# The mix stage of a vision tower: steps reordered, layer normalisation written by ScalarE from PSUM

## What was changed

- `z` is made one turn earlier, at the end of ScalarE's turn (tile `c + 2` in place of `c + 1`); the copy of its scale and offset columns on VectorE goes with it. The pipeline begins one turn earlier.
- On TensorE the grouping matmuls for the token lists stand between the output projection and the residual matmuls of the turn, and no longer behind both. On VectorE the list entries (`ids`, `first_row`) stand ahead of the statistics.
- VectorE no longer writes `y` from PSUM; it makes one column, minus mean times reciprocal deviation. ScalarE reads the sum in PSUM twice, with scale and offset columns, and writes `h1` and then `y`. Before it copied `y` to `h1`. The store of `y`, the reuse of the PSUM buffer and of `rstd` wait on the new semaphore `y_normed`.

```diff
-        bn, mv, rstd = sb("bn", [P, 6]), sb("mv", [P, 2]), sb("rstd", [P, 2])
+        bn, mv, rstd = sb("bn", [P, 6]), sb("mv", [P, 2]), sb("rstd", [P, 3])
...
+        y_normed = sem("y_normed")
...
-        FIRST, LAST, RAMP = -1, TILES + 2, 5
+        FIRST, LAST, RAMP = -2, TILES + 2, 6
... sync: store
-                    sp.wait_ge(s_ln, n * LN + LN)
+                    sp.wait_ge(y_normed, n + 1)
... gpsimd
                         pool.wait_ge(s_ln, n * LN + 3)
+                        if not (first and c < 1):
+                            pool.wait_ge(y_normed, n)
                         nc.gpsimd.tensor_tensor(rstd[:, 1:2], rstd[:, 0:1], cst("minus_half"), ALU.pow).then_inc(rooted, 1)
... vector
-                    if t := tile(base, c, 1):
+                    if t := tile(base, c, 2):
                         n, par, late = t
                         q = Steps(s_z)
...
-                    if t := tile(base, c, 0):
-                        n, par, _ = t
-                        q = Steps(s_ln)
-                        q.start = n * LN
-                        dve.wait_ge(joined, n + 1)
-                        do(q, V_.bn_stats(bn[:], pA[:, par]), alone=True)
-                        do(q, V_.bn_aggr(mv[:], bn[:]))
-                        do(q, V_.tensor_scalar(rstd[:, 0:1], mv[:, 1:2], EPS, None, ALU.add), False)
                     if t := tile(base, c, -3):
                         n, par, late = t
                         q = Steps(s_ids)
...
+                    if t := tile(base, c, 0):
+                        n, par, _ = t
+                        q = Steps(s_ln)
+                        q.start = n * LN
+                        dve.wait_ge(joined, n + 1)
+                        do(q, V_.bn_stats(bn[:], pA[:, par]), alone=True)
+                        do(q, V_.bn_aggr(mv[:], bn[:]))
+                        do(q, V_.tensor_scalar(rstd[:, 0:1], mv[:, 1:2], EPS, None, ALU.add), False)
                     if t := tile(base, c, -2):
                         n, par, late = t
                         q = Steps(s_rk)
...
                         dve.wait_ge(rooted, n + 1)
-                        do(q, V_.tensor_scalar(y[:, bass.ds(n, 1)].rearrange("p o n -> p (o n)"), pA[:, par], mv[:, 0:1], rstd[:, 1:2],
-                                               ALU.subtract, ALU.mult), False)
+                        do(q, V_.scalar_tensor_tensor(rstd[:, 2:3], mv[:, 0:1], -1.0, rstd[:, 1:2], ALU.mult, ALU.mult), False)
... scalar
                         act.wait_ge(s_ln, n * LN + LN)
                         if not (first and c < 2):
                             act.wait_ge(h1_turned, n)
-                        A_.activation(h1[:], y[:, bass.ds(n, 1)].rearrange("p o n -> p (o n)"), ACT.Copy).then_inc(h1_kept, 1)
+                        A_.activation(h1[:], pA[:, par], ACT.Identity, scale=rstd[:, 1:2], bias=rstd[:, 2:3]).then_inc(h1_kept, 1)
+                        A_.activation(y[:, bass.ds(n, 1)].rearrange("p o n -> p (o n)"), pA[:, par], ACT.Identity,
+                                      scale=rstd[:, 1:2], bias=rstd[:, 2:3]).then_inc(y_normed, 1)
...
                     if t := tile(base, c, 1):
-                        n, par, late = t
-                        act.wait_ge(s_z, n * Z + Z)
-                        if not (first and c < 0):
-                            act.wait_ge(z_turned, n)
-                        yt = y[:, bass.ds(n, 1)].rearrange("p o n -> p (o n)")
-                        for f in range(2):
-                            half = slice(f * 256, (f + 1) * 256)
-                            ins = A_.activation(z[:, half], yt[:, half], ACT.Identity, scale=abn[:, par, 0, f:f + 1], bias=abn[:, par, 1, f:f + 1])
-                        ins.then_inc(z_made, 1)
                         residual(*t)
+                        n, _, _ = t
                         act.wait_ge(z_turned, n + 1)
...
                         A_.activation(interT[:], pI[:, 0:P], ACT.Copy).then_inc(i_taken, 1)
+                    if t := tile(base, c, 2):
+                        n, par, _ = t
+                        act.wait_ge(s_z, n * Z + Z)
+                        if not (first and c < -1):
+                            act.wait_ge(z_turned, n)
+                        yt = y[:, bass.ds(n, 1)].rearrange("p o n -> p (o n)")
+                        for f in range(2):
+                            half = slice(f * 256, (f + 1) * 256)
+                            ins = A_.activation(z[:, half], yt[:, half], ACT.Identity, scale=abn[:, par, 0, f:f + 1], bias=abn[:, par, 1, f:f + 1])
+                        ins.then_inc(z_made, 1)
... tensor
                         if late:
-                            pe.wait_ge(s_ln, (n - 1) * LN)
+                            pe.wait_ge(y_normed, n - 1)
                         for j in range(FCH):
                             T_.matmul(pA[:, par], zT[:, j], Wo[:, j], start=(j == 0), stop=False, skip_group_check=True)
-                        for j in range(FCH):
-                            ins = T_.matmul(pA[:, par, j * P:(j + 1) * P], hs[:, par, j], ident, start=False, stop=True, skip_group_check=True)
-                        ins.then_inc(joined, 1)
                     if t := tile(base, c, -3):
...
                         ins.then_inc(grouped, 1)
+                    if t := tile(base, c, 0):
+                        n, par, _ = t
+                        for j in range(FCH):
+                            ins = T_.matmul(pA[:, par, j * P:(j + 1) * P], hs[:, par, j], ident, start=False, stop=True, skip_group_check=True)
+                        ins.then_inc(joined, 1)
```

More of the change, by code:

```diff
@@ L1056, in step @@
                     if t := tile(base, c, -1):
-                        n, _, _ = t
+                        n, par, _ = t
                         act.wait_ge(s_ln, n * LN + LN)
```

## What the kernel has to compute

```python
def _layernorm(x, axis=-1, eps=1e-05):
    m = jnp.mean(x, axis=axis, keepdims=True)
    v = jnp.var(x, axis=axis, keepdims=True)
    return (x - m) / jnp.sqrt(v + eps)

# end of attention: group norm, gamma and beta, output projection
y = (yn * (1.0 - INIT_LAMBDA)).reshape(b, s, e)
return y @ wo.T

# experts: route, shared expert
logits = x @ gate_w.T
topv, topi = jax.lax.top_k(logits, TOP_K)
rw = jax.nn.softmax(topv, axis=-1)
...
sh_inter = jax.nn.silu(x @ sh_gate_w.T) * (x @ sh_up_w.T)
sh_out = sh_inter @ sh_down_w.T
sh_g = jax.nn.sigmoid(x @ sh_gate1_w.T)
out = out + sh_g * sh_out

# the whole
h = _L0_tok_ref(x, ..., 512)
h = _layernorm(h + _L0_attn_ref(h, ...), axis=-1)
h = _layernorm(h + _L0_ffn_ref(h, ...), axis=-1)
```

## Where the time went without the edit

| what | before |
|---|---|
| median of 3 runs | 1524.64 us (1514.97 to 1531.59) |
| profiled execution, its time | 1523.17 us |
| its span in the trace | 1521.1 us |
| mean granted TensorE clock over the span | 0.921 |
| busy share of the span: TensorE, VectorE, ScalarE, GpSimd | 80%, 61%, 46%, 37% |
| from 752.3 to 794.0 us of the span, in the mix loop (41.70 us): TensorE busy | 38.11 us |
| the same stretch: VectorE busy | 34.96 us |
| the same stretch: ScalarE busy | 16.46 us |
| the same stretch: granted TensorE clock | 1.00 |

### Its profile

The page is one execution under the profiler, slowest core; times in us unless marked ns, Lnnn a source line. Parts: engine busy times, 40 slices in busy tenths (PEclk is TensorE's granted clock), DMA queues, the critical chain, the costliest instruction groups (busy, mean ns, idle before and its releaser), DMA issues. The chain is left out here.

```text
span 1521.1 us, 31565 instructions
## 1 busy us (share of the span) xinstructions
PE 1210.0 (80%) x7526; PEld 844.5 (56%) x7527; DVE 932.7 (61%) x2207; ACT 695.7 (46%) x2113; POOL 556.0 (37%) x573
## 2 busy tenths in 40 slices
PE   0154778888887888749999569999999999997565
PEld 0144546555655655535555347777777777775222
DVE  7996168777886888745888813333333333333587
ACT  3274157666775777743343113333333333332333
POOL 0395312221221222010111146666666666665000
PEclk9987889898998999659999769999999999999798
DMA  4001584655464656120000057877777677774995
GB/s 103 1 0 53 121 147 85 117 108 109 99 125 89 111 113 124 16 68 29 25 30 25 17 198 238 280 255 260 253 266 272 235 231 236 265 249 156 385 393 215
DMA packets 77553, 231.98 MB, mean 153 GB/s; under 512 B 15440, under 2 KB 16337, under 8 KB 75154
## 3 DMA queue, kind: packets, MB, share of 16 engines
q1 hardware_dynamic: 50642, 152.58, 36.8%
q0 software_dynamic: 26816, 78.29, 15.3%
HBM read 245.68 MB, written 68.22 MB: 206 GB/s over the span
## 5 line engine op out<-in xcount | busy, mean ns | idle before, releaser
L1521 PE MATMUL d_pG<-d_W,d_XT 128*128 x1280 | 304.8, 381 | 0.0
L607 ACT ACTIVATE b_E<-b_pS,b_negmax 128x256 f32<-128x256 f32 x512 | 236.1, 475 | 135.1 <-DVE b_negmax L529 134.5
L1521 PEld LDWEIGHTS d_pG<-d_W,d_XT 128*128 128x128 f32 x1280 | 232.1, 191 | 25.4 <-issue 0.2
L1351 DVE SCALAR_TENSOR_TENSOR d_inter<-d_ex,d_pG 128x128 f32<-128x128 f32 x160 | 46.2, 289 | 315.0 <-ACT d_ex L1472 315.0
L529 DVE TENSOR_REDUCE b_negmax<-b_pS 128x2 f32<-128x512 f32 x256 | 172.4, 674 | 85.2 <-PE b_pS L676 81.5
L1390 POOL DMA_INDIRECT d_X<-h,d_sourcec x168 | 163.5, 973 | 123.2 <-DVE d_Y L1359 87.3
L1399 POOL DMA_INDIRECT choices<-d_Y,d_destc x160 | 162.9, 1018 | 59.3 <-issue 52.6
L1535 PE MATMUL d_pY<-d_W,d_interT 128*128 x320 | 164.3, 595 | 3.3 <-issue 2.8
L490 POOL TENSOR_TENSOR b_mul<-b_mul 128x256 f32<-128x256 f32 x32 | 23.3, 728 | 331.4 <-DVE b_mul L525 331.4
L1472 ACT ACTIVATE d_ex<-d_pG 128x128 f32<-128x128 f32 x160 | 44.4, 278 | 183.1 <-PE d_pG L1521 183.1
L552 DVE SCALAR_TENSOR_TENSOR b_D<-b_E,b_mixw 128x256 f32<-128x256 f32 x256 | 122.3, 519 | 5.1
(11 more groups left out here) (263 smaller groups left out, 2137.8 us busy)
## 6 DMA issues: line engine op xcount, KB each, us to landing
d_W<-in_w_experts SPq DMA_DIRECT2D x160, 768.0 KB
b_qk<-qk_parts SPq DMA_DIRECT2D x256, 128.0 KB, 4.6
e_G<-choices SPq DMA_DIRECT2D x16, 2048.0 KB, 10.9
qk_parts<-b_split SPq DMA_DIRECT2D x32, 512.0 KB, 3.2
h<-y SPq DMA_DIRECT2D x16, 256.0 KB, 2.0
out<-e_o SPq DMA_DIRECT2D x16, 256.0 KB, 10.1
d_X<-h,d_sourcec POOLq DMA_INDIRECT x168, 4.0
choices<-d_Y,d_destc POOLq DMA_INDIRECT x160, 4.2
```

Source lines behind the costliest of these rows:

```text
L607: ins = A_.activation(E[:, j % 2, g, s], pS[:, j % 2, g, s], ACT.Exp, bias=negmax[:, j % 2, g, s:s + 1], accum_out=sums[:, j % 2, g, s:s + 1])
L1521: ins = T_.matmul(pG[:, u % 2, 0:2 * INTER], XT[:, u % 2, j * P:(j + 1) * P], W[:, bass.ds(at, 1), j * 2 * INTER:(j + 1) * 2 * INTER].rear ...
```

## Forecast, written ahead of the run

The mix loop was taken to run through VectorE, with TensorE the limit afterwards. 0.88 us in some 13 turns (11.4 us) plus 1.5 us drain gave 13 us, forecast 1512 us, range 1504 to 1524.

## Measured

The edit saved 1.4% of the run time.

| what | before | after |
|---|---|---|
| median | 1525.81 us (4 runs, 1514.97 to 1531.59) | 1503.2 us (4 runs, 1492.72 to 1509.21) |
| ratio | | 0.9855, 95% interval 0.9816 to 0.9894 |
| span of the profiled execution | 1521.1 us | 1498.6 us |
| one turn in the mix loop, mean | 10.70 us | 9.62 us |

The account below looks back on a forecast made before the run.

Parts of the forecast that it names:

- Which loop, and which engine becomes the limit: Mix loop: today's 10.66 us turn runs through VectorE; afterwards TensorE limits at 9.8 us, VectorE's own work about 9.1 us.
- the prediction's sum: VectorE's own work per mix tile: 10.66 - 0.86 - 0.66 = about 9.1 us, taking off the counts wait and pass saving.
- The size of a wait: TensorE in the mix loop: waits for c_z (5.4 us) and c_first_row (3.4 us) over ten tiles, 0.88 us a tile.
- The mix term of the sum: Mix stage: 0.88 us in some 13 full turns, 11.4 us, plus perhaps 1.5 us in the drain; 13 us.
- the drain: End of the mix stage: shorter VectorE chain leads directly to the last tile's transposes, perhaps 1.5 us gained.
- The credit for the early z: TensorE in the mix loop: z made a turn earlier is ready for its transposes, removing 5.4 us over ten tiles.
- The rival: Mix turn: ACT's two passes and the earlier grouping add VectorE waits, 11.1 us, 1531 us total; over 1% slower: 0.07.

## Looking back

### Why the time fell by 22.6 us and not by 13

**The main cause.** In the loop of the kernel before, VectorE waited for other engines only once a turn, 0.86 us for TensorE's counts (the matmuls that count each expert's tokens so far). The counts waited for the list entries, and these stood behind the normalisation statistics in VectorE's order. So a turn was all of VectorE's work plus that wait. Moving the list entries ahead of the statistics, and the grouping, whose result they read, ahead of the residual matmuls, with nothing else, lets the statistics run while TensorE counts: VectorE's wait fell to 0.26 us a turn, and the turn from 10.70 to 10.12 us. What then remains is taken by either of the other two parts of the change: with `z` made a turn earlier as well the turn is 9.76 us, with the normalisation written by ScalarE instead 9.61 us, and with all three 9.62 us. The normalisation alone, in the old order, gave 10.43 us; the early `z` in the old order was not tried. Over the 15 turns from the first tile's ranks to the last's, the whole change took 155.9 to 141.7 us: 14.2 us.

**Which loop, and which engine becomes the limit: right.** The prediction said that the old turn ran through VectorE, that TensorE would limit the new one, and that VectorE's saving would not all count. After the change TensorE's matmuls in the loop wait for nothing, and VectorE waits for TensorE's grouping (1.7 us in nine turns). With the 0.81 us pass put back on VectorE and the new order kept, VectorE was the limit at 9.76 us, close to the 10.66 - 0.86 = 9.80 us of the prediction's sum before the pass comes off. So beside the new order, the early `z` included, the shorter VectorE turn is worth 0.14 us a turn.

**The size of a wait: too small.** The new turn was forecast at 9.8 us, by taking TensorE's idle entries in the profile from 10.66: 5.4 us in ten turns for `z` and 3.4 us for the list entries, 0.88 us a turn. The turn fell by 1.08 us, to 9.62. An idle entry counts from the modelled end of the matmul ahead, and the next matmul of an unbroken stream starts before that end. The start-to-start distances around the two waits fell by 0.67 and 0.42 us in a turn where the entries said 0.60 and 0.26. The mix term of the sum, 11.4 us for the turns and 1.5 us for the drain (the last turns, in which the pipeline runs empty), 12.9 us together, measured 14.2 us: the first twelve turns gave 12.5 us, 1.05 us each, and the last three 28.47 - 26.81 = 1.66 us. That the drain came out near its forecast is in part luck: the last turn took 8.61 us in the kernel before at a mean granted clock of 0.84, and 9.99 us at 0.67 in a kernel with the same mix code.

**The credit for the early z: wrong.** The prediction put 0.54 us a turn down to z being made a turn earlier. With z back at its old place and the rest of the change kept, the turn was 9.61 us, and the kernel took 1498.65 us where the kernel before took 1520.12. The two idle entries were priced as separate terms, and they were two places where the engines of one loop met: with nothing but the normalisation moved to ScalarE, TensorE's matmuls no longer waited for z, and their wait for the list entries had grown, from 3.4 us in ten turns to 5.6 us in nine. That the grouping, now ahead of the residual, puts z's readers later, and the shorter VectorE turn puts z's columns earlier, fits these runs.

**The part outside the mix stage: missing.** The sum ended with the mix stage and put nothing on what lies behind it. This is the largest term that it lacked. From the last tile's ranks to the first expert matmul the changed kernel takes 29.5 us and not 33.8: 4.3 us. The cause is the length of GpSimd's program. In the kernel before a load of instructions fell right ahead of the first gather, while the first expert weights were being loaded, and the gather started 3.64 us after the engine's last work; after the change it starts after 0.85 us, and no such load falls near it. Seven increments without use, added to GpSimd's program of the kernel before, gave 0.84 us, with the mix loop unchanged, and 29.1 us for the whole stretch. The change adds seven instructions there by its new waits. Of the 4.3 us 2.8 are this wait. Another 1.4 lie between the first gather and the first expert matmul, where TensorE waited 1.67 us for the rows of the second gather and waits 0.37 us after the change; the three kernels with the old length take 7.1 to 8.5 us for that, the four longer ones 5.7 or 5.8 us, and why the second gather's rows come sooner stays open. The Trainium skill states the mechanism of the load ("Runtime: NRT & Kernel Launch", section "Instruction fetch mechanics"): an engine's program is fetched in blocks, the next while the current one runs, so that crossing a boundary is mostly hidden. These traces agree that a load belongs to a place in the program, as seven instructions moved it, and differ on the hiding: here 2.8 us were not hidden.

**What is left.** The mix stage and this stretch make 18.5 us, inside the 16 to 28 us of the interval. Of the rest, 1.2 us lie ahead of the first tile's ranks, where the first projection took 5.24 us and not 6.54 us, with a mean granted clock of 0.61 and not 0.56 from 668 to 690 us. Kernels with and without the change show 24.7 to 26.3 us for that stretch, so it isn't the change. The last 3.1 us lie behind the first expert matmul. The three kernels with the old length of GpSimd's program take 623.3 to 623.6 us there, the four with the longer one 620.5 to 622.5 us, and the kernel before with nothing but the seven instructions added 622.5 us. The cause stays open. The stages ahead of the mix, the same in all seven kernels, let the first columns for z start between 675.0 and 687.5 us, so single runs differ by more than these remainders.

**The range.** It ended at 1504 us, 0.8 us above the median of 1503.2 us, and the four runs spread from 1492.72 to 1509.21 us. With 14.2 us for the mix and 4.3 us for the stretch behind it the same sum would have said 1506 us. The rival, a slower turn by ScalarE's two passes ahead of the tanh and by the grouping ahead of the residual, did not come: the two passes took 0.78 and 0.77 us, the tanh started as the second one ended, and VectorE had no wait for it.

### What to carry to other kernels

When two nearly full engines wait for each other in every turn, follow the loop that the waits close before pricing them one by one: look for the step that stands behind another only by the order of writing, and move that one first. Here that step alone gave 0.58 of 1.08 us a turn, and the other two parts replaced each other. Price a wait on TensorE by the distance between starts, with the same pair of groups elsewhere as the measure, not by the idle entry alone. When the gain is larger than the stage that was changed, cut both traces at common instructions, and look at idle time put down to "issue" (the engine waited for nothing that the profile shows) with an instruction load in it: a few instructions more can move it, as they did here for 4.3 us.

### What the runs showed of the hardware

- Seven more instructions on GpSimd moved a load of instructions and took the idle time ahead of the first gather from 3.52 to 3.73 us (three kernels) to 0.84 or 0.85 us (four kernels).
- ScalarE reads a 128x512 tile from PSUM with a scale and an offset column in 0.77 or 0.78 us, where the copy of `zT` from PSUM takes 0.60 us.
